# One-hot comparison of a graph attention kernel, its index row read from PSUM

## What was changed

At the start of each pass VectorE copies `iota_b` into a free part of a PSUM bank, as f32, and every comparison reads the row from there. The other operand, the output and all waits stay.

```diff
@@ attention_pass
         p_ps = psum("p_ps", [P, 512])
         small = psum("small", [P, 512])
+        iota_ps = p_ps[:, P:2 * P]
         p2 = p_ps[:, 0:R4].rearrange("p (h t) -> p h t", h=H)
@@ onehots
                 s = q * T + ch * C
-                dve.tensor_tensor(oh[:, s:s + C, :], iota_b[:, :].unsqueeze(1).to_broadcast((P, C, P)),
+                dve.tensor_tensor(oh[:, s:s + C, :], iota_ps.unsqueeze(1).to_broadcast((P, C, P)),
                                   dlr[:, tiles(m, q, ch, C)].unsqueeze(2).to_broadcast((P, C, P)),
                                   ALU.is_equal).then_inc(S["oh"], 1)
@@ start of the VectorE program
-            dve.memset(one[0:1, :], 1.0).then_inc(S["init"], 1)
+            dve.memset(one[0:1, :], 1.0)
+            dve.tensor_copy(iota_ps, iota_b[:, :]).then_inc(S["init"], 1)
             dve.wait_ge(S["init"], L + 1)
```

## What the kernel has to compute

```python
q = (x @ Wq + bq).reshape(n, H, C)          # n = 12500, H = 4, C = 32
k = (x @ Wk + bk).reshape(n, H, C)
v = (x @ Wv + bv).reshape(n, H, C)
e = (ea @ We).reshape(-1, H, C)
kj = k[src] + e
vj = v[src] + e
alpha = einsum('ehc,ehc->eh', q[dst], kj) / sqrt(C)
p = exp(alpha - segment_max(alpha, dst)[dst])
w = p / segment_sum(p, dst)[dst]
out = segment_sum((vj * w[..., None]).reshape(-1, H * C), dst) + x @ Ws + bs
```

## Baseline

| | |
|---|---|
| median of 3 | 6902.28 us (6892.95 to 6907.36) |
| the profiled execution | 6911.34 us, its span 6909.7 us |
| VectorE (DVE) busy | 5897.9 us, 85% |
| GpSimd (POOL) busy | 4766.9 us, 69% |
| TensorE (PE) busy | 4529.4 us, 66% |
| ScalarE (ACT) busy | 3507.9 us, 51% |
| granted TensorE clock | 0.925 |

### Profiler output for the unedited kernel

The page is one execution under the profiler, slowest core; times in us unless marked ns, Lnnn a source line. Parts: engine busy times, 40 slices in busy tenths (PEclk is TensorE's granted clock), DMA queues, the critical chain, the costliest instruction groups (busy, mean ns, idle before and its releaser), DMA issues. The chain is left out here.

```text
span 6909.7 us, 131642 instructions
## 1 busy us (share of the span) xinstructions
PE 4529.4 (66%) x26486; PEld 3376.8 (49%) x26486; DVE 5897.9 (85%) x15548; ACT 3507.9 (51%) x11229; POOL 4766.9 (69%) x4814
## 2 busy tenths in 40 slices
PE   4666667677777666666677777742556666666668
PEld 3555555556666545555556665631323333333336
DVE  4677888889999867788888999987888899999996
ACT  5333334444444223333344444446667777778885
POOL 2577777777777257777777777724777777777772
PEclk7788999999999978998999999976999999999999
DMA  5433333333333343333333333323222222222222
GB/s 203 142 101 101 103 103 103 102 104 102 104 104 103 91 133 102 102 103 102 102 102 102 103 104 103 104 88 119 57 59 58 59 58 59 59 59 59 59 59 86
DMA packets 311498, 650.57 MB, mean 94 GB/s; under 512 B 94408, under 2 KB 169687, under 8 KB 309450
## 3 DMA queue, kind: packets, MB, share of 16 engines
q0 software_dynamic: 217104, 581.09, 29.7%
q1 hardware_dynamic: 82394, 48.94, 2.4%
q10 hardware_dynamic: 11232, 12.47, 0.7%
HBM read 571.58 MB, written 70.59 MB: 93 GB/s over the span
## 5 line engine op out<-in xcount | busy, mean ns | idle before, releaser
L823 POOL DMA_INDIRECT e_kv<-kv,e_idx x3126 | 3111.1, 995 | 967.1 <-issue 915.9
L1451 PE MATMUL m_agg<-m_vals,m_oh 128*128 128x352 f32 x3708 | 1272.8, 481 | 923.5 <-DVE m_vals L1507 923.3
L823 POOL DMA_INDIRECT m_hv<-h_planar,m_idx x1563 | 1527.4, 977 | 484.0 <-issue 463.2
L985 PE MATMUL e_agg<-e_vals,e_ohf 128*128 128x136 f32 x7488 | 1259.6, 308 | 458.5 <-DVE e_vals L1140 413.8
L1451 PEld LDWEIGHTS m_agg<-m_vals,m_oh 128*128 128x128 f32 x3708 | 666.7, 193 | 1529.3 <-issue 1260.8
L985 PEld LDWEIGHTS e_agg<-e_vals,e_ohf 128*128 128x128 f32 x7488 | 1032.2, 203 | 640.6 <-ACT e_vals L1052 409.3
L1063 ACT ACTIVATE e_qw<-e_q_ps 128x12 f32<-128x12 f32 x1248 | 240.0, 192 | 2123.0 <-DVE e_prod L1123 2112.0
L975 PE MATMUL e_q_ps<-qtab,e_ohT 128*128 x7488 | 1168.8, 297 | 26.9 <-ACT e_ohT L1038 26.5
L1123 DVE TENSOR_TENSOR e_prod<-e_kv,e_q_ps 128x384 f32<-128x384 f32 x1248 | 681.3, 546 | 464.7 <-SPq L794 401.2
L975 PEld LDWEIGHTS e_q_ps<-qtab,e_ohT 128*128 128x128 f32 x7488 | 1051.1, 209 | 41.4 <-issue 40.0
L964 PE MATMUL e_ohT_ps<-ident_b,e_oh 128*128 128x128 bf16 x3744 | 451.6, 233 | 807.0 <-DVE e_oh L1108 804.4
(11 more groups left out here) (180 smaller groups left out, 5486.1 us busy)
## 6 DMA issues: line engine op xcount, KB each, us to landing
e_kv<-kv,e_idx POOLq DMA_INDIRECT x3126
kv<-n_kvs POOLq DMA_DIRECT2D x28, 896.0 KB, 4.9
m_hv<-h_planar,m_idx POOLq DMA_INDIRECT x1563
n_xin<-x_p SPq DMA_DIRECT2D x28, 448.0 KB, 4.1
skip<-n_kvs POOLq DMA_DIRECT2D x28, 448.0 KB, 5.6
n_sin<-skip SPq DMA_DIRECT2D x28, 448.0 KB, 4.9
slot_coef<-o_co SPq DMA_DIRECT2D x5, 2496.0 KB, 7.8
m_co<-slot_coef ACTq DMA_DIRECT2D x78, 156.0 KB
```

Of the source, the lines that this page charges most:

```text
L823: pool.indirect_dma_start(out=ring[:, s, :], out_offset=None, in_=table, in_offset=bass.IndirectOffsetOnAxis(ap=idx[:, q * RING * C + s:q ...
L985: last = pe.matmul(agg[:, ch % 2, 0:OW], ohf[:, ch % 2, r, :], vals[:, ch % 2, r, :], start=(r == 0), stop=(r == C - 1))
L1451: last = pe.matmul(agg[:, ch % 2, 0:MW], oh[:, ch % 2, r, :], vals[:, ch % 2, r, :], start=(r == 0), stop=(r == C - 1))
```

## Measured

The kernel now needs 1.8% less time.

The changed kernel took 6777.26 us (6772.84 to 6780.10) against 6901.03 us (6892.95 to 6907.36) for the kernel before, both medians of 4: a ratio of 0.9821, 95% interval 0.9804 to 0.9838, or 124 us less. The profiled execution took 6772.84 us, its span 6771.2 us; that is 138.5 us less than the profiled span of before. Part of this is chance: the profiled execution of before, 6911.34 us, took longer than any of the four timed ones, so a difference between the two traces comes out somewhat too large.

What follows compares the result with a forecast made beforehand. It took the attention passes as bounded in turn by GpSimd's gathers and VectorE's steps. Of about 133 us of gather time put down to the comparison, 100 us reach the end: 6902 less 100 is 6802 us, range 6765 to 6850.

Steps and rivals of the forecast that it cites:

- The main cause: Both attention passes: a comparison with two SBUF operands makes a starting gather wait for its end; one in PSUM should not.
- The comparison costs the same: VectorE's comparison: 547 ns with both operands in SBUF; the product of the same columns, one operand in PSUM, takes 546.
- The rival: Stretched gathers come from something else; PSUM source costs 1248 comparisons 10 ns more each, 12 us, for 6915; slower: 0.02.
- How a gather is held up: Gather issued 0.08 us into a comparison took 1.30 us; one 0.27 us into the product, reading PSUM, took 0.95.
- First term: GpSimd's 3126 gathers, 45 to 50 ns each, 140 to 156 us: nine tenths from the comparison, about 133 us.
- Second term: Where GpSimd sets the pace, for three quarters of the gathers by estimate, the saving reaches the end: 100 us.
- Its picture: In the last part of each attention pass VectorE keeps its own pace and nothing is won.
- That step: In the 1000 us from 1500, VectorE waits only 12.1 us for gathered rows and sets the pace itself.

## Afterwards

### Why the prediction was right, and where its sizes were off

**The main cause.** The kernel became 124 us faster (6901.03 to 6777.26) because GpSimd's 3126 gathers no longer waited for the comparison: 995 ns each before, 947 after, 149.7 us in all. Two more kernels pin it to the second SBUF operand. With the row as f32 but in SBUF the kernel took 6899.78 us beside 6898.37, and the mean gather was 993 ns. With the row in PSUM, but the weights of another operation of the same size moved to SBUF, 73.8 us of gather time and 58.6 us of the kernel's came back. A quicker TensorE isn't it: its granted clock rose from 0.925 to 0.934, but VectorE's products waited for TensorE 56.8 us before and 51.9 after, while their wait for gathered rows fell from 401.2 to 281.7 us. The prediction named this cause and direction, forecast 6802 us within 6765 to 6850, and that held.

**The comparison costs the same.** This was read from a product of the same size with one operand in PSUM, 546 ns against 547, and it held: 545 ns after. The rival, that the PSUM source costs the comparison 10 ns more, did not come about.

**How a gather is held up.** The prediction said that a gather that starts in a comparison with two SBUF operands waits for its end; it read this from single pairs in the timeline, and it held as well. Before, a gather that started 0.27 us into a comparison took 1.10 us, one that started 0.15 us into it 1.22 us, both ending 1.37 us after the comparison's start; after, one that started 0.25 us into it took 0.95 us. Counted over all gathers that started 0.05 to 0.35 us into a comparison, 517 of 517 were stretched before and none of 506 after. The Trainium skill, page "SBUF — State Buffer", section "Who interferes with whom", says that a VectorE instruction with two SBUF inputs contends with a GpSimd instruction that reads SBUF, and that one with at most one does not, outside the 2-port modes. The traces agree in both halves, with those numbers; the gather's indices lie in SBUF. The same section infers that a tensor_tensor with two SBUF inputs leaves the writing of DMA descriptors alone. The traces don't tell the parts of a gather apart, but they agree with that as far as they go: of the 226 gathers that started 0.15 to 0.35 us ahead of a comparison and ran on under it none was stretched, so it is the start of a gather that is held, which would fit the reading of its indices.

**First term mis-sized: the comparison's share of the stretch.** The prediction put nine tenths of 140 to 156 us to the comparison, 133 us, and the rest to shorter operations with two SBUF operands. The measured term is 149.7 us. The 3111.1 us of before, less 3126 undisturbed gathers at 945 ns, are 157 us, so the comparison's share was about 95%. Before, 659 gathers were stretched by over 30 ns; after, 84, and these cost 6 us in all: the short operations seldom catch one.

**Second term mis-sized: the share that reaches the end.** The prediction let three quarters of the gather time reach the end; measured were 124 of 149.7 us, 83%, by the median times, and 134 of 149.7, 90%, where the passes are compared in the same two traces as the gathers. Its picture held for the very end of a pass: with the change in the last quarter of each pass alone the gathers took 27.6 us less and the kernel only 6 us less, as VectorE has no slack there. But the last part is not worth nothing, and up to it everything counts. In the two traces the first three quarters of the steps (to step 468 of 624) took 62 us less in the first pass and 64 in the second, and the gathers up to there 62 and 64 us less too. The rest of each pass gave 3 and 6 us more, of 24 us that its gathers took less in the two together. The prediction took its split from VectorE's small wait for gathered rows, 12.1 us in the 1000 us from 1500 (a window that runs 164 us beyond the pass's last addition), and called VectorE the one that sets the pace there. That step went too far: VectorE waited little, but it had not fallen behind either. In both passes its product of step 468 started 6 us after the end of the last gather it needed, at step 572 7 us; a product that has waited for its rows starts 2 us after that gather's end. (Which chunk a step needs is not in the trace; these times rest on an estimate from how the edges spread over the nodes.) With gathers every 1.30 us and three to a chunk, 6 us is less than two chunks, where the ring has room for 16. So GpSimd still paced most of that stretch, and only the end of the pass came to be VectorE's: after the change the product of step 572 started 10 to 13 us after its last gather's end.

**Together.** 0.83 x 149.7 is 124 us; the forecast was 0.75 x 133, or 100 us. Both terms were too small, and the gain came out 24 us above the forecast, within its range.

### What to carry to other kernels

An operation of VectorE can cost time on GpSimd: where gathers pace a stretch, look in the timeline for those longer than the rest, and at which operation of VectorE they start in. If it is one with both operands in SBUF, a constant operand in PSUM took the cost away here at no price to VectorE (545 ns for 547, and one copy of 0.28 us a pass). To tell who sets the pace, don't go by the waiting time of the other engine alone: see how far behind the producer it runs (here by estimate 6 us, of a ring 16 chunks deep), since an engine that hardly waits may still have no backlog.

### What the runs showed of the hardware beyond that

- The comparison caught more gathers than chance would have. The first 0.4 us of 1248 comparisons are 499 of the 4171 us of both passes, 12%, or 374 gathers if they fell evenly; 628 started there. VectorE's product starts when a chunk has landed, the comparison 0.47 us behind it, and the gathers come every 1.25 to 1.30 us, so the two fall into step: in the kernel before, gathers at 904.55, 908.65, 912.52 and 915.18 us each started in a comparison. The same 384 columns in the weighting, later in the step, caught only half as much gather time (73.8 us for 149.7).
- Two operations with two SBUF operands, back to back, hold a gather through both. With the weighting's weights in SBUF, a gather that started 0.07 us into an operation of one partition and 96 columns took 1.46 us, ending 0.81 us after the end of the 0.54 us weighting behind it. One partition is enough to be caught by: with the weights in PSUM, a gather that started 0.06 us into the same small operation still took 1.00 us for 0.95.
- A comparison can reach a gather that starts ahead of it, over small operations with a single SBUF operand. In the kernel before, 36 of the 37 gathers that started in the first 0.06 us of L1201 (below, with L1202 behind it) were held through the comparison that follows, 20 us in all; after the change, none of 3. What holds such a gather until the comparison starts isn't shown.

```profile
1163.93 0.13 DVE L1201 TENSOR_SCALAR e_cf<-e_ne 1x1 f32<-1x1 f32 x1
1164.00 0.15 DVE L1202 TENSOR_SCALAR e_pc<-e_ne 1x24 f32<-1x24 f32 x1
1164.08 0.54 DVE L1108 TENSOR_TENSOR e_oh<-iota_b,dlr 128x384 bf16<-128x384 bf16 x1
...
1163.94 1.50 POOL L823 DMA_INDIRECT e_kv<-kv,e_idx  x1 [0.30 <-issue]
```

- The message pass has the same cost still: its two additions read f32 operands from SBUF alone. Of its 1563 gathers, 309 were stretched by over 30 ns, 50 us in all, and 307 of them started in one of these additions; whether that time could reach the end was not tried. Its timeline after the change:

```profile
4793.10 0.55 DVE L1505 TENSOR_TENSOR m_vals<-m_prod 128x384 f32<-128x384 f32 x1
4793.21 1.26 POOL L823 DMA_INDIRECT m_hv<-h_planar,m_idx  x1 [0.30 <-issue]
```
